# Metaformer kernel: the attention's two last products in f32r parts, an earlier y2 load and scaling, and other tiles for the experts' layers

**Profiler page.** One profiled execution on the slowest core, in us unless ns is written; L12 is line 12 of the kernel. 1 busy time (PEld: TensorE's weight loads), 2 busy tenths in 40 slices (PEclk: granted clock), 3 DMA queues, 4 the chain that ended last, 5 costly groups with the idle time before them and its releaser, 6 DMA issues. The chain is left out here.

```text
span 9731.3 us, 124055 instructions
## 1 busy us (share of the span) xinstructions
PE 8026.8 (82%) x29618; PEld 4681.8 (48%) x29618; DVE 6779.9 (70%) x12500; ACT 6096.2 (63%) x10583; POOL 3268.7 (34%) x2710
## 2 busy tenths in 40 slices
PE   6999999999999998889889698898888888858300
PEld 4555555555555554444444387787633333318200
DVE  4778887888788787998999676476588888861100
ACT  3888888888889887888888511111376676740000
POOL 1333333333333332777777532032000000010356
PEclk9999999999999998999999899999899999975555
DMA  4466666666666666666666401101488888864441
GB/s 142 96 120 110 121 110 117 112 118 115 112 121 112 121 111 180 247 261 278 253 258 277 177 5 68 71 22 50 137 262 262 257 259 259 262 197 122 2 2 1
DMA packets 1202847, 1436.37 MB, mean 148 GB/s; under 512 B 260449, under 2 KB 1114913, under 8 KB 1164897
## 3 DMA queue, kind: packets, MB, share of 16 engines
q1 hardware_dynamic: 1080994, 1431.63, 54.8%
q10 hardware_dynamic: 99072, 0.40, 1.1%
q0 software_dynamic: 22528, 1.44, 0.3%
HBM read 692.40 MB, written 740.32 MB: 147 GB/s over the span
## 5 line engine op out<-in xcount | busy, mean ns | idle before, releaser
L403 POOL TENSOR_TENSOR ap_x_low<-ap_x,ap_x_high 128x512 fp32r<-128x512 f32 x512 | 664.2, 1297 | 2085.1 <-DVE ap_x_high L82 2085.1
L82 DVE CAST ap_x_high<-ap_x 128x512 fp32r<-128x512 f32 x1024 | 763.3, 746 | 217.1 <-PE ap_pq L90 130.3
L90 PE MATMUL ap_pc<-ap_x_low,g_cen_high 128*128 128x512 f32 x1024 | 803.2, 784 | 79.6 <-POOL ap_x_low L415 78.1
L973 POOL TENSOR_TENSOR rn_xr<-rn_xr,rn_xn 128x512 f32<-128x512 f32 x512 | 649.3, 1271 | 419.7 <-DVE rn_xn L884 419.7
L415 POOL TENSOR_TENSOR ap_x_low<-ap_x,ap_x_high 128x512 fp32r<-128x512 f32 x512 | 660.7, 1291 | 60.2 <-DVE ap_x_high L82 60.2
L1788 POOL DMA_INDIRECT ea_xg<-s_x3t,ea_rowi x32 | 29.2, 913 | 1915.4 <-DVE ea_em L1740 1904.1
L1352 PE MATMUL es_pc<-es_x,g_cen 128*128 128x512 f32 x1024 | 607.5, 677 | 65.6 <-DVE es_x L1440 65.6
L767 PE MATMUL rn_pv<-rn_wy,g_VT 128*128 128x256 f32 x2160 | 551.3, 419 | 132.1 <-DVE rn_xn L884 115.2
L968 POOL TENSOR_TENSOR rn_xr<-rn_xr,rn_wy 128x2048 f32<-128x2048 f32 x128 | 580.5, 4569 | 100.7 <-ACT rn_wy L923 100.7
L823 DVE SCALAR_TENSOR_TENSOR rn_pv<-rn_wy,g_bnss,rn_pv 128x256 f32<-128x256 f32 x1088 | 494.7, 489 | 101.0 <-PE rn_pv L767 80.3
L1571 POOL DMA_DIRECT2D out_dram<-ea_new x672 | 361.8, 538 | 601.9 <-issue 553.2
(11 more groups left out here) (240 smaller groups left out, 21228.7 us busy)
## 6 DMA issues: line engine op xcount, KB each, us to landing
rn_wy<-s_wxs SPq DMA_DIRECT2D x34, 4096.0 KB, 15.8
ap_x<-in_x SPq DMA_DIRECT2D x64, 2048.0 KB, 9.1
s_x1s<-ap_x SPq DMA_DIRECT2D x64, 2048.0 KB, 22.0
s_wxs<-ap_wx SPq DMA_DIRECT2D x64, 2048.0 KB, 16.7
rn_xr<-s_x1s SPq DMA_DIRECT2D x32, 4096.0 KB, 12.3
s_rs<-rn_xr SPq DMA_DIRECT2D x32, 4096.0 KB, 11.3
es_rr<-s_rs SPq DMA_DIRECT2D x64, 2048.0 KB, 19.9
out_dram<-es_x SPq DMA_DIRECT2D x64, 2048.0 KB, 12.2
```

Of the source, the lines that this page charges most:

```text
L82: return eng.tensor_copy(out, x)
L90: m = nc.tensor.matmul(out, w, x, start=(i == 0), stop=(i == len(parts) - 1))
L403: nc.gpsimd.tensor_tensor(by_windows(x1_low, slot), tile_of(x1, slot), by_windows(x1_high, slot), ALU.subtract).then_inc(low1_ready, 1)
L973: t(flat(xr, half)[:, c], flat(xr, half)[:, c], xn[:, u % 4], ALU.add).then_inc(r_ready, 1)
```

**Timings so far.**

| What | us |
|---|---|
| time before, median of 3 runs (lowest, highest) | 9708.08 (9697.52, 9710.33) |
| the profiled execution: its time, its span | 9732.91, 9731.3 |
| TensorE busy (share of the span) | 8026.8 (82%) |
| VectorE busy | 6779.9 (70%) |
| ScalarE busy | 6096.2 (63%) |
| GpSimd busy | 3268.7 (34%) |

**Computes.**

```python
# layer 0, attention
q = jnp.einsum('oc,bchw->bohw', q_w, x) + q_b[None, :, None, None]
Q = _feature_map(_to_seq(q))                      # elu + 1
KV = jnp.einsum('nshd,nshv->nhdv', K, Vn)
Z = 1.0 / (jnp.einsum('nlhd,nhd->nlh', Q, K.sum(axis=1)) + EPS)
out = jnp.einsum('nlhd,nhdv,nlh->nlhv', Q, KV, Z) * S
# layer 1, after the spectral gating
y = jax.image.resize(y, (B, C, H, W), method='bilinear')
# layer 1, experts: 64 experts, 8 tokens for each expert and image
pooled = jnp.einsum('bked,bke->bed', gathered, topv)
h = jax.nn.gelu(jnp.einsum('ebd,edh->ebh', h, weight1), approximate=False)   # 128 (+1) -> 512
out = jnp.einsum('ebh,eho->ebo', h, weight2)                                 # 512 (+1) -> 128
weighted = jnp.einsum('beo,bke->bkeo', out, topv).reshape(Bn, K * E, O)
outputs = outputs.at[jnp.arange(Bn)[:, None], flat_idx].add(weighted)
```

**Change tried.** In the attention pass, GpSimd splits qe and the mask of keys and values (kvd) into a high and a low f32r part, and pden and pnum each become three f32r matmuls. VectorE makes qe at the beginning of its step. In the scan, y2 is loaded in a transfer of its own as soon as the vertical step has read the old one, ahead of the residual's load, and ScalarE scales it one step earlier; the last turn of ScalarE's loop is unrolled. In the experts' layers, the pooled columns become the stationary operand, in strips of 32 columns (four of them used), four experts side by side, and the weights stream past them; the hidden layer is turned back by transposes, and the output goes through a scratch tensor (oes) in memory to reach the layout by experts. The buffer of weights holds four units of 8 experts. SP_FIRST and POOL_FIRST, the experts which SyncE and GpSimd write before they turn to the last image, go from 20 and 44 to 8 and 26.

```diff
-def run_steps(eng, tiles, last_lag, step, peel=2):
+def run_steps(eng, tiles, last_lag, step, peel=2, unrolled=0):
 
     for r in range(peel):
         for k in range(PERIOD):
             step(r, k)
-    with eng.Fori(peel, tiles // PERIOD) as r:
+    with eng.Fori(peel, tiles // PERIOD - unrolled) as r:
+        for k in range(PERIOD):
+            step(r, k)
+    for r in range(tiles // PERIOD - unrolled, tiles // PERIOD):
         for k in range(PERIOD):
             step(r, k)
...
+                if at := locate(r, k, 5, TILES):
+                    turn, slot, t = at
+                    wait(pool, num_ready, t - 1)
+                    wait_alone(pool, q_mapped, t + 1, passed)
+                    high_part(nc.gpsimd, qm_high[:, slot % 2], qe[:, slot % 2]).then_inc(mapped_high, 1)
+                    pool.wait_ge(mapped_high, t + 1)
+                    nc.gpsimd.tensor_tensor(qm_low[:, slot % 2], qe[:, slot % 2], qm_high[:, slot % 2], ALU.subtract
+                                            ).then_inc(mapped_low, 1)
...
-                    nc.gpsimd.tensor_copy(kvd[:], g["kvden"][:, bass.ds(turn // (PAIRS // B) * (2 * C), 2 * C)]).then_inc(kvd_ready, 1)
+                    nc.gpsimd.tensor_copy(kvd[:], g["kvden"][:, bass.ds(turn // (PAIRS // B) * (2 * C), 2 * C)]).then_inc(kvd_in, 1)
+                    wait_alone(pool, kvd_in, turn + 1, passed)
+                    high_part(nc.gpsimd, kvd_high[:], kvd[:]).then_inc(kvd_rounded, 1)
+                    pool.wait_ge(kvd_rounded, turn + 1)
+                    nc.gpsimd.tensor_tensor(kvd_low[:], kvd[:], kvd_high[:], ALU.subtract).then_inc(kvd_ready, 1)
...
-                    pe.wait_ge(q_mapped, t + 1)
+                    pe.wait_ge(mapped_low, t + 1)
                     wait(pe, lnd_ready, t)
-                    mm(pden[:], kvd[:, C:2 * C], qe[:, slot % 2], start=True, stop=True).then_inc(den_ready, 1)
+                    split_product(nc, pden[:], kvd_high[:, C:2 * C], kvd_low[:, C:2 * C], qm_high[:, slot % 2],
+                                  qm_low[:, slot % 2]).then_inc(den_ready, 1)
                     wait(pe, att_ready, t)
-                    mm(pnum[:], kvd[:, 0:C], qe[:, slot % 2], start=True, stop=True).then_inc(num_ready, 1)
+                    split_product(nc, pnum[:], kvd_high[:, 0:C], kvd_low[:, 0:C], qm_high[:, slot % 2],
+                                  qm_low[:, slot % 2]).then_inc(num_ready, 1)
             run_steps(pe, TILES, 12, step)
...
             def step(r, k):
+                if at := locate(r, k, 5, TILES):
+
+                    turn, slot, t = at
+                    dve.wait_ge(q_exped, t + 1)
+                    v.scalar_tensor_tensor(qe[:, slot % 2], qe[:, slot % 2], 1.0, qs[:, slot % 2], ALU.min, ALU.add
+                                           ).then_inc(q_mapped, 1)
...
-            def load(st, half):
-                b = st // (SUPERS // B)
+            def load_r(st, half):
                 sp.dma_start(rr[:, half].rearrange("p w j i -> p w (j i)"),
                              r_s[:, :, bass.ds(st * (SUP * RUN), SUP * RUN)]).then_inc(r_in[half], 16)
+
+            def load_y(st, half):
+                b = st // (SUPERS // B)
                 sp.dma_start(y2[:, half], d["y2s"][:, bass.ds(b * (n + 2) + st % (SUPERS // B) * SUP, SUP + 2), :]
                              ).then_inc(y_in[half], 16)
-            load(0, 0)
-            load(1, 1)
+            for half in range(2):
+                load_y(half, half)
+                load_r(half, half)
 
             def turn_body(turn, more):
                 for half in range(2):
                     st = turn * 2 + half
+                    if more:
+                        sp.wait_ge(v_ready, SUP * (st + 1))
+                        load_y(st + 2, half)
                     sp.wait_ge(x3_ready, SUP * (st + 1))
                     if more:
-                        load(st + 2, half)
+                        load_r(st + 2, half)
                     b = st // (SUPERS // B)
                     sp.dma_start(d["outflat"][:, bass.ds(b, 1), bass.ds(st % (SUPERS // B) * STOK, STOK)],
                                  x3[:, half]).then_inc(x3_out[half], 16)
...
+            act.wait_ge(y_in[0], 16)
+            a(y25[:, 0], y2[:, 0], ACT.Copy, scale=0.25).then_inc(y25_ready, 1)
 
             def step(r, k):
-                at = locate(r, k, 0, TILES)
-                if at and at[1] % SUP == 0:
-                    turn, slot, t = at
-                    st, half = turn * 2 + slot // SUP, slot // SUP
-                    act.wait_ge(y_in[half], 16 * (turn + 1))
-                    wait(act, v_ready, t - SUP)
-                    a(y25[:, half], y2[:, half], ACT.Copy, scale=0.25).then_inc(y25_ready, 1)
                 if at := locate(r, k, 1, TILES):
...
+                at = locate(r, k, -1, TILES)
+                if at and at[1] % SUP == 0:
+                    turn, slot, t = at
+                    half = slot // SUP
+                    act.wait_ge(y_in[half], 16 * (turn + 1))
+                    wait(act, v_ready, t - SUP)
+                    a(y25[:, half], y2[:, half], ACT.Copy, scale=0.25).then_inc(y25_ready, 1)
...
-            run_steps(act, TILES, 14, step)
+            run_steps(act, TILES, 14, step, unrolled=1)
...
-    TURNS = EXPERTS // (2 * PER)
+    UNITS, BUFS = EXPERTS // PER, 4
...
+        STRIP, SIDE = 32, 4
+        GROUPS_OF_4 = EXPERTS // SIDE
+        pooled = s.sb("pooled", [128, EXPERTS * B + STRIP])
+        wbuf = s.sb("wbuf", [128, BUFS, PER, HID])
...
-        SP_FIRST, POOL_FIRST = 20, 44
+        SP_FIRST, POOL_FIRST = 8, 26
...
+        def landed(unit):
+
+            buf = unit % BUFS
+            return sum(16 if u < UNITS else 16 * HC for u in range(buf, unit + 1, BUFS))
+
+        def o_rows(j, i):
+
+            return (d["oes"].rearrange("(j g i) b c -> j i b g c", j=B, i=SIDE)[j, i],
+                    os[STRIP * i:STRIP * i + B, j * TILE:(j + 1) * TILE].rearrange("b (g c) -> b g c", c=C))
...
-            def load1(turn, half):
-                sp.dma_start(wbuf[:, half], d["w1"][bass.ds((2 * turn + half) * PER, PER), 0:C].rearrange("e c h -> c e h")
-                             ).then_inc(w_in[half], 16)
-
-            def load2(turn, half):
+            def load_unit(unit):
+                buf, first = unit % BUFS, unit % UNITS * PER
+                if unit < UNITS:
+                    sp.dma_start(wbuf[:, buf], d["w1"][first:first + PER, 0:C].rearrange("e c h -> c e h")
+                                 ).then_inc(w_in[buf], 16)
+                    return
                 for q in range(HC):
-                    sp.dma_start(wbuf[:, half].rearrange("p e (q o) -> p e q o", q=HC)[:, :, q],
-                                 d["w2"][bass.ds((2 * turn + half) * PER, PER), q * 128:(q + 1) * 128].rearrange(
-                                     "e p o -> p e o")).then_inc(w_in[half], 16)
-            for half in range(2):
-                load1(0, half)
+                    sp.dma_start(wbuf[:, buf].rearrange("p e (q o) -> p e q o", q=HC)[:, :, q],
+                                 d["w2"][first:first + PER, q * 128:(q + 1) * 128].rearrange("e p o -> p e o")
+                                 ).then_inc(w_in[buf], 16)
+            for unit in range(BUFS):
+                load_unit(unit)
...
-            with sp.Fori(1, TURNS) as t:
-                for half in range(2):
-                    sp.wait_ge(hid_ready, 2 * t + half - 1)
-                    load1(t, half)
-            for half in range(2):
-                sp.wait_ge(hid_ready, 2 * TURNS + half - 1)
-                load2(0, half)
-            with sp.Fori(1, TURNS) as t:
-                for half in range(2):
-                    sp.wait_ge(o_ready, 2 * t + half - 1)
-                    load2(t, half)
+            for unit in range(BUFS, 2 * UNITS):
+                used = unit - BUFS
+                if used < UNITS:
+                    sp.wait_ge(hid_ready, PER // SIDE * (used + 1))
+                else:
+                    sp.wait_ge(o_ready, PER // SIDE * (used - UNITS + 1))
+                load_unit(unit)
+            for j in range(B):
+                sp.wait_ge(o_kept, j + 1)
+                for i in range(SIDE // 2):
+                    sp.dma_start(*o_rows(j, i)).then_inc(o_out, 16)
+            sp.wait_ge(o_out, 16 * B * SIDE)
+            sp.dma_start(oe[:], d["oes"]).then_inc(o_in, 16)
...
-            with pe.Fori(0, TURNS) as t:
-                for half in range(2):
-                    pe.wait_ge(w_in[half], 16 * (t + 1))
-                    for e in range(PER):
-                        for q in range(HC):
-                            ex = (2 * t + half) * PER + e
-                            m = mm(pB[:, bass.ds((ex * HC + q) * B, B)], wbuf[:, half, e, q * 128:(q + 1) * 128],
-                                   pooled[:, :, bass.ds(ex, 1)], start=True, stop=True)
-                    m.then_inc(hid_ready, 1)
```

(154 more changed lines are left out.)

**Effect.** The edit saved 3.4% of the run time.

| What | before | changed |
|---|---|---|
| time, median of 4 runs each (lowest, highest), us | 9705.06 (9697.52, 9710.33) | 9372.25 (9368.16, 9374.82) |
| ratio of the two, 95% interval | | 0.9657 (0.9641 to 0.9674) |
| span of the profiled execution, us | 9731.3 | 9373.1 |

What follows compares the result with a forecast made beforehand. The prediction took TensorE to pace the attention pass, VectorE's wait for y2 to cost the scan time, and transfers to become the experts' layers' limit. Savings of 180 + 95 + 85 = 360 us gave 9350 us, range 9210 to 9520.

Steps and rivals of the forecast that it cites:

- 180 us in the attention pass: Attention pass, paced by TensorE: f32r parts save some 0.4 us a tile, about 200 us over 512 tiles, counted as 180.
- 95 us in the scan: Scan: y2 loaded and scaled earlier removes most of VectorE's wait, about 200 us; 95 counted, as other limits stand close.
- 85 us in the experts' layers: Experts' layers: long streams on four strips leave transfers as the limit, some 120 us for both instead of 220; 85 counted.
- nothing in the writes: Final writes: their order changes, not their number, so no gain was counted.
- keeps room: Attention pass: GpSimd gains about 2.6 us a tile beside its 2.6 and still has room.
- ScalarE would come close to the limit: Attention pass: ScalarE, busy 1071 of 1200 us, comes close to being the limit, so 180 us was counted.
- the rival explanation of the shortfall: Attention pass, set up after the measurement: GpSimd and VectorE slow each other throughout; kvd's order matters under 20 us; no chance given.
- the way through memory: Experts' layers: the way through memory gives back about 10 us of the gain.
- the time of the transfers: Experts' layers: the transfers as the limit take some 120 us for both layers.
- The path to slower: Attention pass, scan and layers: GpSimd's chain delays x_low, transfers hold the scan, strips run serially; about 9840 us, slower 0.03.

**Why the prediction was right, and which of its terms were mis-sized.**

The kernel went from 9705.06 to 9372.25 us for three causes. Two products of the attention pass as three f32r parts each cost TensorE less than as float32 matmuls (6.60 to 6.23 us a tile, 126 us in all). The small image y2 no longer waits behind the residual's load (94.5 us). The experts' weights stream past narrow strips of columns, and through a deeper buffer, so that their layers end at the transfers (125 us).

The prediction was 9350 us in a range of 9210 to 9520, as a sum of 180 us in the attention pass, 95 us in the scan, 85 us in the experts' layers and nothing in the writes. Measured were 9372 us, and 126, 94.5, 125 and 10 us for the four. Two terms missed in opposite directions, by 54 and 40 us. That they nearly cancel is luck; the range would have held the time with either miss alone.

- **Attention pass, mechanism right, term too large (180 forecast, 126 measured).** TensorE paced the pass, and three f32r parts are cheaper than one plain float32 matmul. The timelines show starts 0.86 us apart for a float32 matmul and 0.228 us apart for an f32r part, so two products save 2 x (0.86 - 3 x 0.228) = 0.35 us a tile; the median tile went from 6.60 to 6.23 us, 189 us over 512 tiles. The failed step is that GpSimd "keeps room" for its added work. That work was 2.0 us a tile and not the 2.6 us counted, and GpSimd has room for it on average, but none at one place of every 16 tiles: there it waits for the last numerator, copies kvd (the mask of keys and values) and now also splits it, and the low part of x for the next tile (x_low), which TensorE needs first, stands behind that in its queue. TensorE's wait there grew from 2.07 to 3.44 us, and with the slower matmuls behind it the loss over 16 tiles from 3.7 to 5.2 us. With x_low put ahead of kvd in GpSimd's step the changed kernel took 9257.0 us instead of 9372.25. The same move in the kernel before gave 9596.4 us instead of 9703.44 and left every tile at 6.600 us, which shows that this gap was all that kept its tiles from TensorE's pace. That ScalarE would come close to the limit had been the reason for counting 180 and not 200 us; the steady tiles at 6.23 us, the sum of TensorE's own parts (3 x 0.86 + 16 x 0.228 = 6.23), show that it did not hold them.
- **That GpSimd and VectorE slow each other all through that pass was the rival explanation of the shortfall. It happens, and costs nothing in the steady tiles.** Between 1500 and 2500 us VectorE's addition that makes qe went from 680 to 1210 ns on average, and GpSimd's second subtraction from 1289 to 1526 ns. The steady tiles still are the sum of TensorE's parts.
- **Scan, right in mechanism and size (95 forecast, 94.5 measured).** VectorE had waited for the scaled y2 and this for its load, which came behind the residual's 2 MB. With the load alone put back behind the residual, and the scaling still early, the kernel took 9459.86 us and the scan 87 us more: the load's place is the cause, and the scaling's is worth at most 8 us. Of the 184 us that VectorE's idle time before the vertical step lost, half came back on balance as other waits. The largest of these stands at the addition of the residual (0 to 129.7 us over the scan). There VectorE waits for the store of a half of the output buffer: in 29 of 29 waits over 0.5 us that store had landed 0.24 to 0.35 us before. With 43 MB of added loads the scan grew by 49 us, a third of their time at 276 GB/s, and 48 of them stand at that same wait. So it was right to count 95 and not 200 us, and what stands close behind is the store's landing.
- **Experts' layers, mechanism right, term too small (85 forecast, 125 measured).** The layers were expected to end at the transfers, 120 us for both and 10 us for the way through memory. They do end at the transfers (the last weights land at 8660.3 us), but both layers took 91 us (8572.9 to 8663.8 us in the trace), at 278 GB/s on average, and the way through memory 8 us (8663.9 to 8671.5 us). The mis-sized term is the time of the transfers, 91 us instead of 120: four units of weights lie in the buffer when the pooled columns are ready, and only 12 of 16 have to come. With two units in the buffer, from the pooled columns to the first write took 135.6 us instead of 120.6, so the deeper buffer is worth 15 us and the new form of the layers 110 us, its higher granted clock (0.75 instead of 0.50) included.
- **Writes, nothing counted and nothing shown.** Their stretch came out 10 us shorter, but with the old handover (SyncE and GpSimd turn to the last image after 20 and 44 experts, not 8 and 26) in the changed kernel it was 20 us shorter still. GpSimd's queue writes as many tokens as before and ends last, whatever the handover.
- **The path to slower did not come about.** It had GpSimd's chain delaying the whole pass and slowing VectorE's casts, the scan held by its transfers, and the strips running one after another at half the clock. The chain delays TensorE once in 16 tiles, and the casts took 640 ns on average where they had taken 749 (1500 to 2500 us). The scan is held in part by its stores. Four strips took 1.06 us together, at a granted clock of 0.82 on average in the first 53 us and 0.64 after.

The strips are seen in the timeline of TensorE in the hidden layer of the changed kernel, one group of four experts:

```profile
8579.30 1.06 PE L1708 MATMUL ea_pH<-ea_wbuf,ea_pooled 128*32 128x512 f32 x8
...
8580.30 0.65 PE L1697 MATMUL ea_pT<-g_iden,ea_new 128*128 128x128 f32 x4
...
8580.89 1.06 PE L1708 MATMUL ea_pH<-ea_wbuf,ea_pooled 128*32 128x512 f32 x8
```

Eight records of 512 columns, four matmuls, take 1.06 us together, and one full-width float32 matmul of 512 columns takes 1.02 us in the attention pass. The four strips run at the same time. The Trainium skill, in "TensorEngine Tiling (Array Packing)", section "Key Properties", says that different tiles can load weights and multiply in parallel; this trace agrees, with the 1.06 us. A group takes 1.59 us with its transposes, and the output layer waits 29.6 us for its weights, as the groups by line from 8572 to 8665 us show:

```profile
L1723 PE MATMUL ea_pN<-ea_wbuf,ea_hh 128*32 128x128 f32 x512 | 26.5, 393 | 29.6 <-DMA ea_wbuf<-in_w 29.6
...
L1708 PE MATMUL ea_pH<-ea_wbuf,ea_pooled 128*32 128x512 f32 x128 | 19.8, 701 | 5.8 <-DMA ea_wbuf<-in_w 5.1 <-DVE ea_pooled L1829 0.7
```

Both layers' matmuls are busy for 26.5 + 19.8 us, where they had been busy for 109.4 us each with the weights as the stationary operand.

**What to carry to other kernels.**

Where one engine paces a software pipeline, compare the median and the mean distance of its tiles: a difference points to gaps that most tiles do not have and that the averages of busy time hide, here one in every turn of 16. Before adding work to a helper engine, look at what stands behind it in that engine's queue at its rarest step, above all behind a wait for another engine, and put first what the pacing engine needs first. When two loads are issued together, issue the one that is needed first by itself and as soon as its buffer is free; then look for the next wait, here that for a store. Where few columns meet many weights, let the weights stream past narrow strips of columns.

**What the runs showed of the hardware.**

- A gap of 2.07 or 3.44 us on TensorE is followed by float32 matmuls of 1.2 to 1.9 us instead of 1.02, at a granted clock of 0.59 or 0.53 over the stretch behind it (2011.1 to 2015.0 us before, 2058.5 to 2062.1 us in the changed kernel); behind a gap of 0.94 us they kept 1.02 us at a clock of 1.00. A short wait of a pacing TensorE so costs more than its length: in the changed kernel 5.2 us every 16 tiles for 3.44 us of standing.
- VectorE's cast of 128x512 takes 0.41 to 0.43 us when GpSimd is still as it starts. A cast that starts within GpSimd's second subtraction ends 0.28 to 0.35 us behind it (124 of 124 between 1000 and 3000 us in the changed kernel) and takes up to 1.53 us, as here, the first two lines from the timelines of the two engines at one place, the third a cast with GpSimd still:

```profile
2027.54 1.78 POOL L434 TENSOR_TENSOR ap_x_low<-ap_x,ap_x_high 128x512 fp32r<-128x512 f32 x1
2028.09 1.52 DVE L85 CAST ap_x_high<-ap_x 128x512 fp32r<-128x512 f32 x1
2031.95 0.42 DVE L85 CAST ap_x_high<-ap_x 128x512 fp32r<-128x512 f32 x1
```

- VectorE's addition for qe (0.68 us before) and GpSimd's second subtraction (1.29 us before) start almost together in the changed kernel. In 154 of 305 tiles the addition took over 1 us, up to 1.84, and in 131 others the subtraction over 1.6 us, up to 1.85; never both. The Trainium skill, in "SBUF — State Buffer", section "SBUF: two separate sides", says that GpSimd and VectorE, in its two-port modes or with two inputs from the buffer, hold a shared pair of ports exclusively, and the later one waits. The trace agrees, for this addition with its two inputs and for the casts.
- The experts' weights of the first layer, in rows of 2 KB, come at 387 to 396 GB/s (8580 to 8590 us in the changed kernel), those of the second, in rows of 512 B, at 287 to 291 GB/s (8610 to 8655 us), with the DMA engines full in both. Whether the length of the rows makes the difference was not tested:

```profile
8580.00:8585.00 5.00, 5.00 (x40) 1.73 (x36) 0.67 (x3) 1.79 (x3) 0.00 (x0) 1.00 1.05 396
...
8610.00:8625.00 15.00, 6.38 (x144) 5.33 (x136) 0.00 (x0) 0.00 (x0) 0.00 (x0) 0.68 1.18 291
```

- The scan's mix of loads and stores went from 276 to 294 GB/s when a second load of y2 was added, at the same share of busy DMA engines (0.89).
